# A two-layer Perceiver block on one core: key blocks of 512 and 384, a self-attention with multiplied-out weights, and merged vector instructions

### Which function is being tuned?

```python
x = x + L0_xattn(ln(x), ctx, mask)   # 16 heads of 64, keys and values ctx @ Wkv
x = x + L0_attn(ln(x))               # 16 heads of 16, window plus linear attention
x = x + L0_ffn(ln(x))                # 4096 experts, 8 heads choose 8 each
x = x + L1_xattn(ln(x), ctx, ctx)    # one head, all 4096 rows
x = x + L1_attn(ln(x))               # one head of 256, below
x = x + L1_ffn(ln(x))                # 8 experts and a shared one

def L1_attn(x):
    Q, K, V = x @ wq + bq, x @ wk + bk, x @ wv + bv
    s = where(mask, -1e9, Q @ K.T / 16)
    return softmax(s) @ V @ wo + bo
```

### What does the change do?

**First cross attention.** The range is found in groups of 64 rows instead of blocks of 512 (`GRP`, `GROUPS`), and is covered by turns of 896 rows: one block of 512 and one of 384, `TILES = (4, 3)`, 7 tiles of 128. The start is moved so that the last turn ends with the context where it can. The loop is over turns, and its body holds both blocks. In the second block every loop over key tiles runs to 3, every width is 384, and for p modulo 4 equal to 3 there is no value tile: two products less, and a one-column memset in place of the copy. The context is padded by 1024 instead of 512 columns, and the mask's rows in SBUF by 96 words, set to zero at the start.

**Fifth layer.** The weights are multiplied on the chip at the start of layer four, `wqk5` from wq and wk, `wvo5` from wv and wo, in the place of most of the filler (26 becomes 4), and at the start of layer five the bias terms. The queries' projection by `wqk5` is then scored against `xnT` itself, and the exponentials are applied to `xnT` times `wvo5`. So the projection to k, its bias and copy, the transposes of the result and the products with `wo` go, and the division adds straight to the residual. New are eight one-column products for `r5`, the bias term of each query's score, ahead of the scores, and six filler transposes. The copies of the turned exponentials are divided between VectorE and ScalarE.

**Mixing.** The three products of `one_hots` become one instruction of 3 x 512 columns, the two of `weigh` one over two PSUM banks. `one_hots(1)` moves from the top of the loop to its bottom, with a first one ahead of the wait for `gelu_ready`. Behind the last `weigh` VectorE now spreads two bias columns (`bq_rep`, `bv_rep`).

The diff, cut to its core:

```diff
+GRP = 64
+GROUPS = S2 // GRP
-NBLK = S2 // BLK
+TILES = (4, 3)
+OFFSET = (0, 4 * P)
+TURN = sum(TILES) * P
+PER = TURN // GRP
+NTURN = (GROUPS + PER - 1) // PER
...
-        bank = [ctx.enter_context(nc.psum_tensor(f"bank{i}", [P, 512], F32)) for i in range(8)]
+        banks = ctx.enter_context(nc.psum_tensor("bank", [P, 8, 512], F32))
+        bank = [banks[:, i, :] for i in range(8)]
...
             step(nc.vector.tensor_scalar(begin, both[:, 0:1], float(GROUPS), float(GROUPS - 1), ALU.add, ALU.min))
             step(nc.vector.tensor_tensor(minus_span, begin, both[:, 1:2], ALU.add))
+            step(nc.vector.tensor_scalar(more, blk_ends[:, 2 * GROUPS:], minus_span, None, ALU.is_gt))
+            step(nc.vector.tensor_reduce(n, more, AX.X, ALU.add))
+            step(nc.vector.tensor_scalar(last, n, -float(PER), float(GROUPS), ALU.mult, ALU.add))
+            step(nc.vector.tensor_scalar(last, last, 0.0, begin, ALU.max, ALU.min))
...
+            def keys_and_values(p, tiles):
...
+                nc.tensor.matmul(bank[2 * s][:, 0:size], lhsT=wkv[:, 0, own], rhs=ctx_a[:, 0:size], start=True, stop=False)
+                if k < tiles:
+                    nc.tensor.matmul(bank[2 * s + 1][:, :], lhsT=ctx_a[:, tile], rhs=wkv[:, 0, cols],
+                                     start=True, stop=False)
...
+            with pe.Fori(0, n_turns) as i:
+                for stage in range(2):
+                    tiles, tiles_kept = TILES[stage], TILES[1 - stage]
...
+                    pe.wait_ge(ctx_landed, i * 96 + (48 * stage + 48))
+                    keys_and_values(0, tiles)
+                    turn(-1, 1, tiles_kept, base16, base32)
+                    keys_and_values(1, tiles)
+                    for p in range(XP):
+                        own_or_kept = tiles if p >= 2 else tiles_kept
+                        scores(p, 0, tiles, base8, base32)
...
-            turn_xn(pe, 4, (bank[0], bank[1]), spare=26, spare_bank=5)
             pe.wait_ge(late_w_in, 128)
+            for k, (left, right) in enumerate(((2, 3), (0, 1))):
+                for c in range(DC):
+                    for h in range(DC):
+                        mm = nc.tensor.matmul(bank[2 + k][:, c * D:(c + 1) * D], lhsT=w5[:, left, h, c * P:(c + 1) * P],
+                                              rhs=w5[:, right, h, :], start=h == 0, stop=h == DC - 1)
+                mm.then_inc(folded5_psum, 1)
+            turn_xn(pe, 4, (bank[0], bank[1]), spare=4, spare_bank=5)
+            pe.wait_ge(folded5_ready, 2)
...
-            turn_xn(pe, 5, (bank[0], bank[1]), spare=26)
+            pe.wait_ge(reps_set, 1)
+            for k, (left, name) in enumerate(((0, "L1_attn_bk"), (1, "L1_attn_bq"))):
+                for c in range(DC):
+                    for h in range(DC):
+                        nc.tensor.matmul(bank[4][:, 2 * k + c:2 * k + c + 1], lhsT=w5[:, left, h, c * P:(c + 1) * P],
+                                         rhs=column(name, h), start=h == 0, stop=h == DC - 1)
+            for h in range(DC):
+                mm = nc.tensor.matmul(bank[5][:, 0:D], lhsT=bv_rep[:, h, :], rhs=w5[:, 3, h, :],
+                                      start=h == 0, stop=h == DC - 1)
+            turn_xn(pe, 5, (bank[0], bank[1]), spare=4)
...
+            pe.wait_ge(folded5_ready, 3)
+            for t in range(TT):
+                for c in range(DC):
+                    nc.tensor.matmul(bank[4][:, 4 + t:5 + t], lhsT=xnT[:, c, t * P:(t + 1) * P],
+                                     rhs=fold_cols[:, c:c + 1], start=c == 0, stop=False)
+                for h in range(DC):
+                    mm = nc.tensor.matmul(bank[4][:, 4 + t:5 + t], lhsT=bq_rep[:, h, :], rhs=column("L1_attn_bk", h),
+                                          start=False, stop=h == DC - 1)
+            mm.then_inc(qkv5_psum, 1)
+            pe.wait_ge(qkv5_ready, 2)
+            for t in range(TT):
+                for c in range(DC):
+                    mm = nc.tensor.matmul(bank[6 + t][:, 0:T], lhsT=q5T[:, c, t * P:(t + 1) * P], rhs=xnT[:, c, :],
+                                          start=c == 0, stop=c == DC - 1)
+                mm.then_inc(s5_psum, 1)
+            for t in range(TT):
+                dst = bank[2][:, t * D:(t + 1) * D]
+                for c in range(DC):
+                    mm = nc.tensor.matmul(dst, lhsT=xnT[:, c, t * P:(t + 1) * P], rhs=wvo5[:, c, :],
+                                          start=c == 0, stop=c == DC - 1)
+            mm.then_inc(qkv5_psum, 1)
+            for k in range(6):
+                nc.tensor.transpose(bank[3][:, k % 4 * P:(k % 4 + 1) * P], ident[:, :], ident[:, :])
...
-            pe.wait_ge(bias_added, 3)
-            turn_and_project(pe, 2, att_flat, (2, 3), w5[:, 3], (4, 5))
...
             take_root(act, 4)
+            act.wait_ge(folded5_psum, 1)
+            nc.scalar.copy(wvo5[:, :, :], bank[2][:, :].rearrange("p (c n) -> p c n", c=DC)).then_inc(folded5_ready, 1)
             keep_first(act, 4, (6, 7))
             act.wait_ge(xnT_psum, 7)
             nc.scalar.copy(xnT[:, 0, :], bank[0][:, 0:T]).then_inc(xnT_ready, 1)
+            act.wait_ge(folded5_psum, 2)
+            nc.scalar.copy(wqk5[:, :, :], bank[3][:, :].rearrange("p (c n) -> p c n", c=DC)).then_inc(folded5_ready, 1)
...
-                for w in range(3):
-                    ins = nc.vector.tensor_tensor(hot_hi[:, g, w], hit_hi[:, g], over(2 + w, ET), ALU.mult)
-                ins.then_inc(hot_ready, 1)
+                nc.vector.tensor_tensor(hot_hi[:, g], hit_hi[:, g].unsqueeze(1).to_broadcast([P, 3, ET, GS]),
+                                        chosen_h[:, 2:5, bass.ds(at, GS)].unsqueeze(2).to_broadcast([P, 3, ET, GS]),
+                                        ALU.mult).then_inc(hot_ready, 1)
...
-                for t in range(TT):
-                    own = hidden[:, :, bass.ds(at + t * P, GS)]
-                    ins = nc.vector.tensor_tensor(own, bank[2 + 2 * g + t][:, :].rearrange("p (h s) -> p h s", h=ET),
-                                                  own, ALU.mult)
-                ins.then_inc(hidden_ready, 1)
+                own = hidden_th[:, :, :, bass.ds(at, GS)]
+                nc.vector.tensor_tensor(own, banks[:, 2 + 2 * g:4 + 2 * g, :].rearrange("p t (h s) -> p t h s", h=ET),
+                                        own, ALU.mult).then_inc(hidden_ready, 1)
...
             one_hots(0, 1, 0)
+            one_hots(1, 2, GS)
             dve.wait_ge(gelu_ready, ET // 2)
             with dve.Fori(0, P // GS // 2 - 1) as i:
                 two, at = dve.snap(i * 2), dve.snap(i * (2 * GS))
-                one_hots(1, two + 2, at + GS)
                 weigh(0, two + 1, at)
                 one_hots(0, two + 3, at + 2 * GS)
                 weigh(1, two + 2, at + GS)
+                one_hots(1, two + 4, at + 3 * GS)
...
+            for h in range(DC):
+                nc.vector.tensor_copy(bq_rep[:, h, :], column("L1_attn_bq", h).to_broadcast([P, P]))
+                ins = nc.vector.tensor_copy(bv_rep[:, h, :], column("L1_attn_bv", h).to_broadcast([P, P]))
...
             dve.wait_ge(p5T_psum, 1)
-            nc.vector.tensor_copy(p5T, bank[0][:, :]).then_inc(p5T_ready, 1)
+            nc.vector.tensor_copy(p5T[:, 0], bank[0][:, 0:T]).then_inc(p5T_ready, 1)
+            bo = rows[:, ROWS.index("L1_attn_bo") * D:(ROWS.index("L1_attn_bo") + 1) * D]
+            step(nc.vector.tensor_tensor(bo, bo, bank[5][:, 0:D], ALU.add))
             add_bias("L1_attn_bo")
...
+            for t in range(TT):
+                dve.wait_ge(o5_psum, t + 1)
+                nc.vector.scalar_tensor_tensor(x_res[:, t], bank[4 + 2 * t][:, 0:D], l4[:, t:t + 1], x_res[:, t],
+                                               ALU.mult, ALU.add).then_inc(x_ready, 1)
```

More of the change, by code:

```diff
@@ L524, in turn @@
                     pe.wait_ge((pT_even, pT_odd)[e], base16 + (u + 3))
-                    for k in range(KT_PER):
+                    for k in range(tiles):
                         mm = nc.tensor.transpose(bank[4 + e][:, k * P:(k + 1) * P],
@@ L528, in turn, with values @@
                     mm.then_inc(pT_psum, 1)
-            def values(p, base8, base16):
+            def values(p, tiles, base8, base16):
                 m, into = p % XP, bank[6 + p % 2]
@@ L586, in _, with scores @@
-            values(-2, n_blocks * 8, n_blocks * 16)
-            turn(-1, 1, n_blocks * 16, n_blocks * 32)
+            def scores(p, t, tiles, base8, base32):
+                s, size = slot_of(p, t), tiles * P
+                pe.wait_ge(k_ready, base8 + (p + 1))
+                if p == XP - 1:
+                    pe.wait_ge(prob_ready, base32 + (2 * (2 * p + t - 2) + 4))
+                elif p == 0 or t == 1:
+                    pe.wait_ge(k_ready, base8 + (p + t + 1))
+                    pe.wait_ge(v_ready, base8 + (p + t + 1))
+                else:
+                    pe.wait_ge(prob_ready, base32 + (4 * p + 2))
+                for e in range(2):
```

(32 more changed lines are left out.)

388 lines of the change are left out of this document (181 added, 207 removed).

### What did one profiled run look like?

One profiled execution on the slowest core, in us unless ns is written; L12 is line 12 of the kernel. 1 busy time (PEld: TensorE's weight loads), 2 busy tenths in 40 slices (PEclk: granted clock), 3 DMA queues, 4 the chain that ended last, 5 costly groups with the idle time before them and its releaser, 6 DMA issues.

```text
span 486.2 us, 8648 instructions
## 1 busy us (share of the span) xinstructions
PE 453.0 (93%) x3217; PEld 320.0 (66%) x3217; DVE 285.0 (59%) x967; ACT 180.9 (37%) x444; POOL 6.4 (1%) x9
## 2 busy tenths in 40 slices
PE   4999999999999899978899899899899999979997
PEld 3645555455455588856758788788646778767774
DVE  7266676676667654787689889500336554435243
ACT  2446665755665602777223220000024333223110
POOL 4000000000000000000000000000000000000000
PEclk9999999999999999999999995689899999988999
DMA  8400001000004906100089278000291000000000
GB/s 296 141 2 2 0 1 45 1 0 0 0 0 160 359 6 266 82 1 1 2 263 329 74 239 195 0 0 1 51 379 54 0 1 1 0 1 1 0 1 22
DMA packets 21694, 36.20 MB, mean 74 GB/s; under 512 B 1696, under 2 KB 18209, under 8 KB 21025
## 3 DMA queue, kind: packets, MB, share of 16 engines
q1 hardware_dynamic: 21664, 35.82, 22.9%
HBM read 35.55 MB, written 0.26 MB: 74 GB/s over the span
## 4 chain that ended last, share of the span: by engine, by line
issue 44%; PE 37%; DVE 15%; ACT 2%; POOL 1%; DVEq 0%; DMA 0%; POOLq 0%
PE bank L824 6%; PE bank L985 6%; PE bank L890 4%; PE bank L865 3%; PE bank L870 2%; PE bank L999 2%; PE bank L814 1%; DVE region_a L1538 1%; PE bank L879 1%; DVE region_a L1596 1%; PE bank L793 1%; PE bank L1003 1%; DVE region_a L1535 1%; DVE region_g L1604 1%; PE bank L382 1%
## 5 line engine op out<-in xcount | busy, mean ns | idle before, releaser
L1062 ACT ACTIVATE region_g<-bank,nm_new 128x512 f32<-128x512 f32 x64 | 43.4, 683 | 40.8 <-DVE nm_new L1326 40.0
L1321 DVE CUSTOM_DVE_ANT_0 bank<-bank,bias_h 128x512 f32<-128x512 f32 x64 | 43.0, 713 | 7.5 <-issue 7.5
L526 PEld LDWEIGHTS bank<-ident,region_g 128*128 128x128 f32 x264 | 28.2, 140 | 24.8 <-issue 12.1
L526 PE MATMUL bank<-ident,region_g 128*128 128x128 f32 x264 | 36.2, 280 | 0.8 <-ACT region_d L1043 0.8
L543 PE MATMUL bank<-region_d,region_a 128*64 128x256 f32 x288 | 35.0, 385 | 0.0
L566 PE MATMUL bank<-region_a,qT 64*128 64x512 f32 x128 | 34.7, 618 | 0.0
L324 ACT ACTIVATE root<-var 128x2 f32<-128x2 f32 x6 | 1.2, 203 | 84.0 <-DVE var L334 84.0
L824 PE MATMUL bank<-region_u,region_g 128*128 128x256 f32 x128 | 30.4, 403 | 1.5 <-issue 1.5
L1043 ACT COPY region_d<-bank 128x512 f32<-128x512 f32 x50 | 27.6, 587 | 11.0 <-PE bank L526 11.0
L824 PEld LDWEIGHTS bank<-region_u,region_g 128*128 128x128 f32 x128 | 26.0, 204 | 5.6 <-issue 1.6
L814 PE MATMUL bank<-region_a 64*128 64x32 bf16 x768 | 27.2, 249 | 2.2 <-DVE region_a L1596 2.2
(11 more groups left out here) (317 smaller groups left out, 807.4 us busy)
## 6 DMA issues: line engine op xcount, KB each, us to landing
region_d<-in_downT SPq DMA_DIRECT2D x2, 2048.0 KB, 10.2
region_u<-in_up SPq DMA_DIRECT2D x2, 2048.0 KB, 12.3
region_a<-in_ctx SPq DMA_DIRECT2D x1, 3072.0 KB, 16.1
region_d<-in_w_q SPq DMA_DIRECT2D x1, 2048.0 KB, 12.2
region_d<-in_ctxT SPq DMA_DIRECT2D x1, 2048.0 KB, 9.9
region_d<-in_ctxT SPq DMA_DIRECT2D x2, 1024.0 KB, 16.0
region_u<-in_wg SPq DMA_DIRECT2D x1, 1728.0 KB, 8.2
region_u<-in_wu SPq DMA_DIRECT2D x1, 1728.0 KB, 13.2
```

Of the source, the lines that this page charges most:

```text
L526: mm = nc.tensor.transpose(bank[4 + e][:, k * P:(k + 1) * P], prob[:, u % 2, e, k * P:(k + 1) * P], ident[:, :])
L1062: nc.scalar.activation(prob[:, u % 2, e, :], bank[2 * s + e][:, :], ACT.Exp, scale=-1.0, bias=nm_new[:, p, t, e:e + 1], accum_out=l_blk[:, ...
L1321: ins = nc.vector.tensor_tensor_reduce(bank[2 * s + e][:, :], bank[2 * s + e][:, :], bias_h[:, t, :], -1.0, 3e38, ALU.add, ALU.min, accum_ ...
```

### How fast was the old version?

| what | time |
|---|---|
| median of 3 runs | 486.81 us (485.98 to 500.19) |
| the profiled execution, its own time | 488.01 us |
| its span from first to last instruction | 486.2 us |
| TensorE busy | 453.0 us |
| VectorE busy | 285.0 us |
| ScalarE busy | 180.9 us |

### What happened to the run time?

The edit saved 3.9% of the run time.

The changed kernel takes 466.97 us, the median of 4 runs (465.59 to 467.96), against 487.44 before in the same comparison: a ratio of 0.9606, 95% interval 0.9556 to 0.9655. The ratio leaves out the one slow run of the kernel before, 500.19, and is not the quotient of the two medians. The forecast was 463.2, so the measured median is 3.8 us above it. The execution with a profile took 467.74, with a span of 465.9, so 20.3 us of span went where the sum had 23.6: 3.3 us less. (The rest comes from the medians: the profiled execution lies 0.8 over its median here, and 1.2 over it before.) Later the changed kernel was run again beside the experiments (e5): 467.22 (6 runs), ratio 0.9593 [0.9549, 0.9636].

What follows compares the result with a forecast made beforehand. TensorE's own work bounds the first cross attention, VectorE the mixing, and a dependent chain the fifth layer. Terms sum to -23.6 us: 488.0 profiled becomes 464.4, or 463.2 us for the median; range 457.5 to 469.

Steps and rivals of the forecast that it cites:

- the clock that gives nothing back: Rival, chance 0.15: TensorE's lower clock stays at the fourth and fifth layers and elsewhere; 466.5 us, up to 468.5.
- the lost double rate: Rival, chance 0.06: the mixing's merged mask product falls to one result a cycle, 1.75 us instead of 0.95; 467.8 us.
- Block 2 at 384 columns: First cross attention: narrower key, score, transpose and value work in the second block saves 14.7 us, bounds 13 to 16.
- The cover: Block 2: TensorE's work still hides VectorE's and ScalarE's replies; little slack in the two short pairs, 0.2 us taken off.
- The start: Range finding before the first key product: ready 0.9 us later, costing +0.1 us, bounds 0 and +0.9.
- Mixing: Mixing loop: merged mask products and weighings shorten each unit to 3.55 us, saving 1.1 us, bounds 0 and -1.5.
- Fourth layer: Fourth layer's start: weight products delay it, +0.15 us, but keep TensorE busy and win back clock, -1.0 us.
- Fifth layer: Projection to layer norm: the chain falls from 17.75 to 11.4 us, saving 6.35 us, bounds -4.0 and -7.5.
- LN6: Layer norm of layer six: reads SBUF instead of PSUM, saving 0.2 us.
- The clock elsewhere: Lower clock in mixing, first expert products and layer six's start: -0.5 us for all, bounds +1.5 and -3.
- the chain in block 2: Rival, chance 0.06: VectorE's and ScalarE's replies end last in every pair, about 8.2 us; total time 472 us.
- the two turns: Rival, chance 0.02: the range found needs two turns of the first cross attention's loop; about 596 us.

Runs made afterwards that it cites:

- e5: The changed kernel itself, run once more beside the experiments: 467.22 us (6 runs), ratio 0.9593 to the kernel before.
- e1: The changed kernel with both blocks of a turn 512 keys wide instead of 512 and 384: 480.01 us, ratio 0.9868 to the kernel before.
- e9: The changed kernel without the fifth layer's row term, a shift of whole score rows that softmax drops: 466.14 us, ratio 0.9591 to the kernel before.
- e7: The changed kernel with the constant of the fifth layer's row term made once, ahead of the layer norm: 468.3 us, ratio 0.9601 to the kernel before.
- e4: The kernel before with only the changes to the fourth layer's start and the fifth layer (multiplied weights): 480.77 us, ratio 0.9881.
- e8: The changed kernel with eight filler transposes on TensorE behind the first cross attention's loop: 467.26 us, ratio 0.958 to the kernel before.
- e2: The changed kernel with the mixing as before, three mask products and two weighings a unit: 468.87 us, ratio 0.9656 to the kernel before.
- e3: The changed kernel with the 4 MB transfer of the fourth layer's keys held back behind the second mixing unit: 464.1 us, ratio 0.955 to the kernel before.

### Why was the prediction near, and where its 3.3 us went?

The range held the time, and by the traces it is the forecast case that came true. By the time alone it couldn't be told: 466.97 lies nearer to two rivals, 466.5 for the clock that gives nothing back and 467.8 for the lost double rate, than to the forecast. Point by point, in span:

- *Block 2 at 384 columns*, forecast -14.7, measured -12.8 over both blocks (e1). The pair was right, 7.34 for 7.27, by errors that cancel, which is luck: the score products behind a key step take 0.96, not 0.745, and full key steps 2.34, not 2.55. The step that failed is "for p = 3 and 7 the value products go": the forecast had these steps at 1.39 us and their pairs at 5.9 (its own terms give 6.1, and its sum of 14.9 goes with 6.1). They take 2.06, and the pair from 108.91 to 115.85 takes 6.94. Two such pairs miss 1.7 us of the term. The cover that I had called little slack was gone, and the forecast's own sign of being wrong, waits inside block 2, came in part: 0.41 us in each short step. "Block 1 keeps its shapes and its 74 us" was wrong too, without harm: its first `turn` and two `values` work on three kept tiles, and block 2's on four, 1.2 us moved from one to the other.
- *The start*, +0.1, measured +0.39 in this trace. The forecast priced VectorE's new instructions and not TensorE's: the four records that count the seen groups (L486, now L506) have 64 columns instead of 8 and take 0.59 us for 0.25. Kernels with the new range start their first key product anywhere from 19.4 to 20.5 us, so one trace doesn't settle a size.
- *Mixing*, -1.1, measured +0.2, outside its bounds. The instruction of 0.95 us is there:

```profile
285.87 0.95 DVE L1655 TENSOR_TENSOR region_a<-region_a 128x1536 bf16<-128x1536 bf16 x1
287.02 1.23 DVE L1663 TENSOR_TENSOR region_g<-bank,region_g 128x1024 f32 x1 [0.19 <-PE bank L837]
```

 VectorE now waits for TensorE (0.19) in every second unit, nearly as forecast, and a unit takes 3.61 for 3.55. The mechanism was right and is worth up to 1.0. What the sum lacked is the hole of 1.11 us, which wasn't in the trace of before.
- *Fourth layer*, +0.15 and -1.0, measured 0.0 and -1.5: L865, the successor of L835, takes 1.99 us for its eight. The forecast mis-sized this: the products brought all of the clock back, 1.5 of the 1.75 us that it had put as lost, not 1.0. It came back in every kernel with the multiplied weights. (L835 had not run behind "only a few transposes": 26 filler records and four more, up to 347.8, and a wait of 1.32 us stood ahead of it.)
- *Fifth layer*, -6.35, measured -6.5. The chain is the forecast's nearly step for step, 11.24 for 11.4 us, with the products with the values at full clock and the fillers (411.81) ahead of the transposes. The scores started at 3.5 and not at 4.0: 0.2 of it is the late start, which didn't come, and 0.3 that the sixteen one-column records behind the projection take 1.7 us, 106 ns each, not 131. What ended last was the product with the values, not the bias additions. By the floor of about 25 ns that the Trainium skill gives in "TensorE: Matmul & The Clock Gate", Wait — 56ns, not 53.3ns?, an estimate for the sixteen records is 0.4 us; the trace has 1.7. That floor isn't what binds here: each record has a weight load of its own, of 128 columns, and the trace shows these 16 loads busy for 1.70 of the 1.70 us. And by e9 the records were worth only 0.4 on the path, because the scores wait for VectorE's copies as well, which without the records end 3.1 us after the projection's start. So records of 25 ns would not have made the time 1.6 us lower either.
- *LN6*, -0.2, measured -0.3.
- *The clock elsewhere*, -0.5. This is where the second part of the miss lies: the narrow block comes with one fall, +1.1 us behind the loop here, and the products with the experts' outputs got 1.1 back. The bounds covered it. The fall ahead of the fifth layer, which the changed kernel's own two traces don't show, came in 3 of the 8 profiled executions with sixteen one-column records and in e7 with twenty.

The misses add up: 1.9 for block 2, 1.3 for the mixing with its hole, 0.3 at the start and 0.5 for the clock elsewhere, less 0.65 at the fourth layer, 0.15 at the fifth and 0.1 at LN6, make 3.1 of the 3.3 us.

Of the rivals, the lost double rate is out by the 0.95 us, the chain in block 2 by the pair of 7.34, the two turns by the length of the loop. "The clock gives nothing back" is out for L835 and for the value products, although its number came nearest; its doubt about one-column products was borne out in part (e1, e4, e7, e8). That nearly all of the chances lay on faster was right too.

### What carries over to other kernels?

When an engine-bound loop is cut by a quarter, price each step by what its reply needs, not by its own products alone: the steps that shrink most uncover the chain first. Read the clock as a resource that an edit can spend: a shortened block, and one-column products ahead of a wait, went with falls that cost 1.0 to 1.6 us each, and fillers in every idle spot around them went with full clock there and with times within 1 us of each other. And a large transfer need not start as soon as it can: held back until the loop had run once, it was still in time for its layer and took 1.1 us out of the loop.

### What was not expected of the hardware?

A fall of the clock takes the same size again and again: in the sums over 1 us windows, the isolated ones lose 1.7 us of clock each, and cost 1.0 to 1.6 us of time. Two executions of the changed kernel agreed to 0.2 us at every stage, with the isolated falls at the same places, while kernels whose edits come only later (e2, e3, e7) had the first fall elsewhere, with starts of the loop 0.3 to 0.5 us earlier. In the mixing, with 96 products of 32 columns a unit, TensorE is busy for 94% of the time (283.41 to 297.86), and the granted clock over all of it (271.60 to 302.61) is 0.66, which is half clock for some 21 of the 31 us. And of two 64-row products, one on either half of the array, the second costs little: `L529` takes 0.91 us for two records of 384 columns alone, and with two of 512 columns on the other half both are done 1.13 us after the first start (117.44 to 118.57).
